# Mask and decay of the cross-attention maxima added by VectorE inside the max instruction

**Trace summary.** How to read it: one execution, slowest core, us unless ns; L and a number is a source line. 1 busy time by engine, 2 the same in 40 slices (tenths; PEclk the granted TensorE clock), 3 DMA queues, 4 the chain that set the end, 5 groups by cost and what they waited for, 6 DMA issues and landing times. The chain is left out here.

```text
span 1061.1 us, 19234 instructions
## 1 busy us (share of the span) xinstructions
PE 898.2 (85%) x7596; PEld 515.3 (49%) x7596; DVE 560.8 (53%) x1402; ACT 401.2 (38%) x719; POOL 160.1 (15%) x330
## 2 busy tenths in 40 slices
PE   4739699999996984778487699999988699999998
PEld 3527455555553663444275456555545233333343
DVE  4562645455535495699626556666517243334433
ACT  2324342444444662100234406555544233333333
POOL 4360310000003116343304020100100000000000
PEclk9959899999997698899698899999998899999999
DMA  4000100000000000000001000000000877777774
GB/s 177 1 0 2 40 1 1 2 2 1 2 2 1 1 1 1 0 1 0 1 1 40 1 2 3 3 3 4 2 2 16 183 167 173 161 171 176 172 166 103
DMA packets 19593, 47.32 MB, mean 45 GB/s; under 512 B 2609, under 2 KB 12849, under 8 KB 15409
## 3 DMA queue, kind: packets, MB, share of 16 engines
q1 hardware_dynamic: 19504, 46.10, 18.0%
HBM read 44.52 MB, written 1.57 MB: 43 GB/s over the span
## 5 line engine op out<-in xcount | busy, mean ns | idle before, releaser
L1079 DVE TENSOR_REDUCE AR<-PS 128x3 f32<-128x384 f32 (+1 forms) x256 | 160.0, 625 | 135.3 <-PE PS L949 73.1
L1166 ACT ACTIVATE AR<-PS 128x384 f32<-128x384 f32 (+1 forms) x256 | 139.2, 545 | 146.5 <-PE PS L949 79.9
L1748 DVE TENSOR_TENSOR AR<-AR 128x512 f32<-128x512 f32 x128 | 88.5, 692 | 148.2 <-ACT AR L1771 135.4
L1785 PE MATMUL PS<-AR 128*128 128x512 f32 x256 | 135.3, 610 | 10.4 <-DVE AR L1748 10.4
L1771 ACT ACTIVATE AR<-PS 128x512 f32<-128x512 f32 x128 | 76.4, 597 | 156.7 <-PE PS L1828 156.6
L1828 PE MATMUL PS<-AR 128*128 128x512 f32 x256 | 131.5, 596 | 0.0
L933 PE MATMUL PS<-KS,QS 32*128 32x256 f32 (+1 forms) x512 | 126.5, 326 | 0.0
L913 PE MATMUL PS<-QS,KS 32*128 32x256 f32 (+1 forms) x512 | 119.9, 313 | 4.6 <-ACT AR L1166 3.1
L924 PE MATMUL PS<-MT,SEL 32*128 32x256 f32 (+1 forms) x512 | 120.1, 314 | 0.0
L913 PEld LDWEIGHTS PS<-QS,KS 32*128 32x128 f32 x512 | 74.9, 183 | 69.1 <-issue 38.0
L1785 PEld LDWEIGHTS PS<-AR 128*128 128x128 f32 x256 | 40.4, 190 | 84.7 <-DVE AR L1748 83.5
(11 more groups left out here) (275 smaller groups left out, 1487.5 us busy)
## 6 DMA issues: line engine op xcount, KB each, us to landing
AR<-gates SPq DMA_DIRECT2D x64, 512.0 KB, 6.3
AR<-in_ctxT SPq DMA_DIRECT2D x8, 256.0 KB, 3.1
AR<-in_wup SPq DMA_DIRECT2D x32, 64.0 KB, 1.8
AR<-in_wdown SPq DMA_DIRECT2D x32, 64.0 KB, 2.0
W<-in_wts SPq DMA_DIRECT2D x2, 768.0 KB, 8.8
X<-in_x SPq DMA_DIRECT2D x4, 256.0 KB, 4.0
out_x<-AR SPq DMA_DIRECT2D x4, 256.0 KB, 2.2
RO<-in_rows SPq DMA_DIRECT2D x1, 738.0 KB, 6.3
```

The source lines that it names most:

```text
L1079: dve.tensor_reduce(M[b % 2][:, :, pos_], PS[:, a % 3, 0:NCOL].rearrange("p (x c) -> p x c", x=NBLK), AX_X, ALU.max).then_inc(n_("max"), 1)
L1166: act.activation(PT[:, h % 8, 0:NCOL], PS[:, 3 + slot(h) % 3, 0:NCOL], ACT.Exp)\
L1748: dve.tensor_tensor(hw[c % 2], chunk(CB[k % 3], c), si[c % 2], ALU.mult)\
L1785: pe.matmul(acc(c), lhs, hw[c % 2][0:rows_], start=False, stop=True, skip_group_check=True)\
```

**Timings so far.**

| what | value |
|---|---|
| median of 3 runs | 1063.73 us (1063.23 to 1066.03) |
| the profiled execution | 1062.83 us, its span 1061.1 us |
| busy over the span: TensorE, its weight loads, VectorE, ScalarE, GpSimd | 85%, 49%, 53%, 38%, 15% |
| row maxima (`maximum`), causal layer | 128 instructions, mean 558 ns; 73.2 us idle before them, 73.1 us of it ended by the mask products |
| row maxima, layer with decay | 128 instructions, mean 691 ns; 62.1 us idle before them, 60.3 us of it ended by the decay products |
| first 22 maxima of the layer with decay | one every 1.00 us (613.82 to 634.86 us) |
| exponentials of the layer with decay, 640 to 770 us | 108 in 130 us, one per 1.20 us |
| ScalarE, causal layer, 200 to 300 us | 97 instructions, 19 per batch of 16 heads: one head per 1.22 us |
| granted TensorE clock in 150 to 325 us and 600 to 775 us | 1.00 of full speed (2.4 GHz) |

**Reference program.**

```python
# layer 0: ctx attends to x, causal          # layer 1: x attends to ctx, with a time decay
scores = einsum('bhqd,bhkd->bhqk', Q, K) / sqrt(8)
scores = where(causal_mask, scores, -inf)    # layer 0
decay  = -time_decay * abs(pos[:, None] - pos[None, :])
scores = scores + decay[None, None, :, :]    # layer 1
attn   = softmax(scores, axis=-1)
ctx    = einsum('bhqk,bhkd->bhqd', attn, V)
```

**Change tried.** The row maxima now come from two VectorE instructions per head, one for each half of the queries; each adds a table to the scores, writes the sum to a scratch buffer in SBUF and keeps the maximum of each row. The table (`BIAS`, 384 or 512 columns) holds the mask or the decay and is built once in each layer, before the loop. TensorE adds neither mask nor decay to the first set any more: one of the two `bias` calls of a step, `off_blocks` and the operand `EQ` are gone. The first set is signalled (`A`) in the step in which its scores are made, and no longer at the end of the step after.

```diff
-            NBLK = 3 if causal else 2
+            KEYS_AT = [0, P] if causal else [0, S]
...
-            EQ = own("EQ", NV * S, F32R)
...
-            cut, at = arena(cx, 8300)
+            cut, at = arena(cx, 9800)
             MASK = cut(P, BF16)
             MX = cut(2 * NV * P)
             MX5 = MX.rearrange("p (v t i r) -> p v t i r", v=NV, t=2, i=4)
-            M = [cut(NBLK * H).rearrange("p (t h) -> p t h", t=NBLK) for _ in range(2)]
+            M = [cut(2 * H).rearrange("p (t h) -> p t h", t=2) for _ in range(2)]
+            NB = P + S if causal else 2 * S
+            BIAS = cut(NB)
+            summed = [cut(NB) for _ in range(3)]
...
+            widei = cut(2 * S).bitcast(I32)
...
+                        pool.memset(BIAS, 0.0).then_inc(zero, 1)
                     else:
+                        pool.iota(widei.rearrange("p (t c) -> p t c", t=2), pattern=[[P, 2], [-1, S]], base=0,
+                                  channel_multiplier=1).then_inc(n_("iota"), 1)
...
+                        for c in (0, 2 * P):
+                            pool.affine_select(out=BIAS[:, c:c + P], in_=BIAS[:, c:c + P], compare_op=ALU.is_ge,
+                                               fill=-BIG, base=0, pattern=[[-1, P]], channel_multiplier=1)\
+                                .then_inc(table, 1)
...
+                    dve.tensor_copy(BIAS, widei).then_inc(s, 1)
...
+                    dve.scalar_tensor_tensor(out=BIAS, in0=BIAS, scalar=-1.0, in1=BIAS, op0=ALU.mult,
+                                             op1=ALU.max).then_inc(s, 1)
...
+                    dve.tensor_scalar(BIAS, BIAS, dec[:, 0:1], -1.0, ALU.mult, ALU.mult).then_inc(n_("decay_rows"), 1)
...
-                    if not causal:
-                        act.wait_ge(n_("eqp"), 1)
-                        act.activation(EQ[:, :], bank(0, 3)[:, 0:NV * S], ACT.Copy).then_inc(n_("sel"), 1)
...
-                    if not causal:
-                        for k in range(2 * NV):
-                            last = pe.transpose(bank(0, 3)[:, k * P:(k + 1) * P], EX[:, k * P:(k + 1) * P],
-                                                ident[:, :])
-                        last.then_inc(n_("eqp"), 1)
...
-                        pe.matmul(PS[:, a % 3, c0:c0 + KEYS[t]],
-                                  QS[r:r + 32, bass.ds(stack_col(b, g) + t * P, P)],
-                                  KS[r:r + 32, bass.ds(stack_col(b, g), KEYS[t])],
-                                  start=(t == 0), stop=True, skip_group_check=True)
-
-                    def off_blocks(a, t):
-
-                        r = place(a)[2]
-                        pe.matmul(PS[:, a % 3, S * t:S * t + S], SEL[r:r + 32, t * P:(t + 1) * P],
-                                  EQ[r:r + 32, S * t:S * t + S], start=False, stop=True, skip_group_check=True)
-
-                    def bias(bk, transposed):
+                        return pe.matmul(PS[:, a % 3, c0:c0 + KEYS[t]],
+                                         QS[r:r + 32, bass.ds(stack_col(b, g) + t * P, P)],
+                                         KS[r:r + 32, bass.ds(stack_col(b, g), KEYS[t])],
+                                         start=(t == 0), stop=True, skip_group_check=True)
+
+                    def bias(bk):
                         if causal:
-                            pair = (identb[:, :], MASK)[::1 if transposed else -1]
-                            pe.matmul(PS[:, bk, NCOL:NCOL + P], pair[0], pair[1], start=False, stop=True,
+                            pe.matmul(PS[:, bk, NCOL:NCOL + P], identb[:, :], MASK, start=False, stop=True,
                                       skip_group_check=True)
-                            return pe.matmul(diagonal(bk), pair[0], over(pair[1], 2), start=False, stop=True,
+                            return pe.matmul(diagonal(bk), identb[:, :], over(MASK, 2), start=False, stop=True,
...
-                    def step(first, second, lead, late):
+                    def step(first, second, lead):
 
                         if first is not None:
                             begin(first)
                             if first is not None:
                                 score(first, t)
                             if second is not None:
-                                less_max(second, t)
+                                subtracted = less_max(second, t)
                             if lead is not None:
-                                score_q(lead, t)
-                            if late is not None and not causal:
-                                off_blocks(late, t)
+                                scored = score_q(lead, t)
+                        if lead is not None:
+                            scored.then_inc(n_("A"), 1)
                         if second is not None:
-                            bias(3 + slot(second) % 3, True).then_inc(n_("S"), 1)
-                        if late is not None:
-                            bias(late % 3, False).then_inc(n_("A"), 1)
+                            bias(3 + slot(second) % 3).then_inc(n_("S"), 1)
...
-                        dve.tensor_reduce(M[b % 2][:, :, pos_],
-                                          PS[:, a % 3, 0:NCOL].rearrange("p (x c) -> p x c", x=NBLK), AX_X,
-                                          ALU.max).then_inc(n_("max"), 1)
-                        if causal and pos_ == H - 1:
-                            m = M[b % 2]
-                            dve.wait_ge(n_("max"), a + 1)
-                            dve.tensor_tensor(m[:, 1, :], m[:, 1, :], m[:, 2, :], ALU.max).then_inc(n_("folded"), 1)
+                        for t in range(2):
+                            c = KEYS_AT[t]
+                            last = dve.tensor_tensor_reduce(
+                                out=summed[a % 3][:, c:c + KEYS[t]], in0=PS[:, a % 3, c:c + KEYS[t]],
+                                in1=BIAS[:, c:c + KEYS[t]], scale=1.0, scalar=LOW, op0=ALU.add, op1=ALU.max,
+                                accum_out=M[b % 2][:, t, pos_:pos_ + 1])
+                        last.then_inc(n_("max"), 1)
...
-                        if causal:
-                            pool.wait_ge(n_("folded"), b + 1)
-                        else:
-                            pool.wait_ge(n_("max"), H * (b + 1))
+                        pool.wait_ge(n_("max"), H * (b + 1))
```

More of the change, by code:

```diff
@@ L612, in cross @@
             KX5 = KX.rearrange("p (g t i r) -> p g t i r", g=4, t=KT, i=4)
-            EX = cut(2 * NV * P)
-            EX5 = EX.rearrange("p (v t i r) -> p v t i r", v=NV, t=2, i=4)
             gapi = cut(P).bitcast(I32)
+            widei = cut(2 * S).bitcast(I32)
             posi = cut(2).bitcast(I32)
@@ L644, in _ @@
                         pool.memset(VBALL[:, b], 0.0).then_inc(zero, 1)
-                    for t_ in (KX, MX, EX):
+                    for t_ in (KX, MX):
                         pool.memset(t_, 0.0).then_inc(zero, 1)
@@ L658, in _ @@
                                 .then_inc(n_("ones"), 1)
-                    pool.wait_ge(zero, B + (5 if causal else 4))
+                    pool.wait_ge(zero, B + (5 if causal else 3))
                     for g in range(4):
@@ L679, in decay_rows @@
                     dve.tensor_tensor(side[:, 0, :], below[:, 0:4], below[:, 1:5], ALU.add).then_inc(s, 1)
-                    dve.wait_ge(n_("iota"), 2)
+                    dve.wait_ge(n_("iota"), 3)
                     dve.tensor_copy(gap, gapi).then_inc(s, 1)
                     dve.tensor_copy(pos, posi).then_inc(s, 1)
-                    dve.wait_ge(s, 5)
+                    dve.tensor_copy(BIAS, widei).then_inc(s, 1)
+                    dve.wait_ge(s, 6)
                     dve.tensor_copy(dec[:, 1:2].bitcast(F32R), dec[:, 0:1]).then_inc(s, 1)
@@ L689, in decay_rows @@
                                              op1=ALU.max).then_inc(s, 1)
-                    dve.wait_ge(s, 10)
+                    dve.scalar_tensor_tensor(out=BIAS, in0=BIAS, scalar=-1.0, in1=BIAS, op0=ALU.mult,
+                                             op1=ALU.max).then_inc(s, 1)
+                    dve.wait_ge(s, 12)
                     dve.tensor_tensor(dec[:, 2:3], dec[:, 0:1], dec[:, 1:2], ALU.subtract).then_inc(s, 1)
-                    dve.wait_ge(s, 11)
+                    dve.wait_ge(s, 13)
                     dve.tensor_scalar(DEC, ident[:, :], dec[:, 0:1], -1.0, ALU.mult, ALU.mult).then_inc(s, 1)
+                    dve.tensor_scalar(BIAS, BIAS, dec[:, 0:1], -1.0, ALU.mult, ALU.mult).then_inc(n_("decay_rows"), 1)
                     for t in range(2):
@@ L706, in decay_rows @@
                                     .then_inc(s, 1)
-                    dve.wait_ge(s, 36)
+                    dve.wait_ge(s, 38)
                     for t in range(2):
@@ L713, in decay_rows @@
                         for v in range(2):
[L714 to L717, removed]
+                            dve.tensor_copy(MX5[:, v, t, :, 16:32],
```

(14 more changed lines are left out.)

**Estimate beforehand.** VectorE was to become the bound, level with TensorE in the causal loop. Causal 16 us less some 3, second loop 3 us, given back by 1 us and 1 us: about 14 us less, 1050 us, 8 in 10 between 1034 and 1068.

**Outcome.** Change in run time: +3.6%.

The changed kernel is slower: 1.036 of the time before, with an interval of 1.028 to 1.045. The profiled execution took 1097.71 us (span 1096.0 us, before 1061.1 us), and its mean granted TensorE clock is 0.841, before 0.929.

What follows compares the result with a forecast made beforehand.

Steps and rivals of the forecast that it cites:

- the pace of TensorE: Both cross-attention loops: with the products gone, TensorE could run at about 1.03 us a head, from about 1.2 us.
- the gain of 16 us in the causal loop: Causal loop: 105 heads with a lead x 0.15 = 16 us, less some 3 us for engines waiting on each other.
- a dear fused instruction: Both loops: some 0.1 us more per half takes the causal gain, adds about 23 us, 1083 us; any slower end 0.16.
- 0.87 and 1.00 us a head: VectorE's fused pair, causal and second loop; with gaps and other work VectorE asks for 1.04 and 1.17 us a head.
- two terms of three: What leaves TensorE: off-block products next to nothing, decay products 0.2 us a head, causal mask products 0.17 us a head.
- the off-block products cost nothing: Second loop: they start together with the other score products, in another row group, so removing them saves next to nothing.
- The pair of mask products: Causal loop: one of two pairs of mask products leaves TensorE, saving 0.17 us a head.
- The eight decay products: Second loop: half of the 16 decay products leaves TensorE, 0.43 / 2 = 0.2 us a head.
- The gain that the sum had promised: Whole kernel: both loops' gains less waiting, slower first heads and table building, about 14 us less.
- 0.03 in the second: Second loop: VectorE barely under the old pace, 105 x 0.03 = 3 us, given back by first heads and table.

**Why the prediction was wrong.**

The prediction was about 14 us faster, 1050 us, and the kernel became 3.6% slower. The main cause is TensorE's granted clock. When the mask, decay and off-block products of the first set of scores (the one from which the maxima are taken) were taken out, it fell to 0.50 (1.2 GHz) in the run-ahead of the causal loop (its first 23 heads, of which only the first set is made), at about 158 us, and came back only at about 304 us; that loop took 215.8 us instead of 179.3. The loop with decay was at 0.50 from about 649 to 684 us and from about 803 us to its end, and took 188.5 us instead of 183.9. With two filler products (of 512 columns, which compute nothing) instead of one behind each run-ahead head of the changed kernel, and nothing else, the profiled run had the clock at 1.00 there and through both main parts, its loops took 171.8 and 171.4 us, and the kernel took 0.985 of the time before (1042.5 to 1055.4 us in three of four runs) instead of 1.036.

- **The step that failed** is the pace of TensorE, "about 1.03 us a head", on which the gain of 16 us in the causal loop rests: all products left were priced at the durations of the trace before, and those hold at its granted clock of 1.00. At half the clock the causal loop needed 1.69 us a head (70 heads in 118 us). That the clock could fall was not among the ways to be wrong, though the page before shows it at 5 to 8 tenths in several slices of other stages.
- **TensorE's busy time gave no warning.** In the three microseconds in which the clock fell (157 to 160 us) TensorE was busy 3.00 of 3.00 us. What had changed was the mix: a run-ahead head of the causal loop had its two score products on 32 rows, 384 columns of mask products and 512 of filler on all rows, in 0.90 us (158.80 to 159.70 us before); after, the same without the mask products, in 0.74 us while the clock was still 1.00. The Trainium skill, page "TensorE: Matmul & The Clock Gate", section "What's actually happening", says that the throttled state is the default and activity lifts it, and names two levels, 1.2 and 2.4 GHz. They are the levels seen here, 0.50 and 1.00. The same page of the Trainium skill, in its section "HAM oscillation — how this bites in real kernels", ties the fall to gaps in TensorE's work. At 157 to 160 us, where the clock fell, this trace's busy time shows no gap, and the measurement decides.
- **The rival that was named, a dear fused instruction, is not it.** With all old products kept and only the max instruction replaced by the fused one (a table of zeros), the kernel took 0.9995 of the time before. With the products taken out and the old reduce kept it took 1.014 (runs of 1079 to 1135 us), with the clock at 0.50 from 160 to 253 us. (The price of this rival was also added up wrongly: its own terms, 13 us of causal gain lost and 23 us more in the second loop, make about 1086 us from 1050, not 1083.)
- **VectorE was mis-sized.** The prediction added the accumulator's 0.082 us to each half and came to 0.87 and 1.00 us a head, so that VectorE would be the bound. The trace after has the next fused instruction start together with that read: 0.35 us from start to start for 256 columns, 0.22 for 128 (231.23 to 231.45 us), hence about 0.57 and 0.70 us a head, as much as the reduce took (0.558 and 0.691).
- **What leaves TensorE was read rightly in two terms of three.** That the off-block products cost nothing holds: at full clock the decay products follow 0.44 us after the scores with them and without. The pair of mask products had been priced at 0.17 us a head, and the causal step went from 0.86 to 0.70 us. The eight decay products had been priced at half of their record, 0.2 us, and the step with decay went only from 0.80 to 0.69 us.
- **The gain that the sum had promised exists at full clock**, and in the second loop it is larger. In the profiled run with two filler products in the run-ahead the heads came every 1.06 us (causal) and 1.09 us (decay), against 1.21 in both before. That is 0.15 us, as predicted, in the first loop, and 0.12 instead of 0.03 in the second, where VectorE had been taken for the bound.

What in the mix the clock answers to was not separated, nor why one of the four runs with two filler products in the run-ahead took 1133 us (its mean granted clock was 0.819, that of the profiled run 0.921); and whether the two longest runs of the changed kernel (1158 and 1183 us, mean granted clock 0.784 and 0.761) lost their time in the same loops is not shown, as they have no trace.

**What to carry to other kernels.**

Before products are taken off TensorE, look at the granted clock of the stretch and at what else keeps it there: the saving is worth its durations only if the clock stays. A run-ahead or warm-up part that becomes lighter can set the clock for much of the loop behind it, and a few filler products there are cheap (here 23 a loop turned 1.036 into 0.985, though one run in four took 1133 us), while one in every step cost more than the change had saved (1.013). A fused instruction with an accumulator is priced from start to start in a row of them, not as the sum of its two records.

**What the runs showed of the hardware.**

- In the changed kernel the clock fell to 0.50 while TensorE was busy 3.00 of 3.00 us (157 to 160 us), and stayed there with TensorE busy for 24.85 of 25 us (175 to 200 and 275 to 300 us), a spell of some 146 us.
- It also fell about 15 us after the last row maxima of a loop: at about 803 us in the changed kernel, and at about 301 us with two filler products in the run-ahead. In the other cross-attention loop of either run it was still 1.00 some 26 us after them.
- At half clock the two score products of a run-ahead head with their filler took 1.26 us instead of 0.74.
- The accumulator's read, a record of 0.083 us, ran while the next fused instruction had begun; a pair of halves cost no more than one reduce.
- A product of 384 columns on all rows in front of each step's 32-row score products cost 0.16 us in the causal step (0.86 us against 0.70), which ends in mask products on all rows, and 0.26 us in the step with decay (0.95 against 0.69), which ends in products of 32 columns' width.
